# A graph kernel whose first layer runs in four stages instead of five, with maximum, weights, attention and norm of a panel in one turn

## The chip, the cores and the metric

The kernel runs on one core of a Trainium2 chip. Five engines work side by side, each through its own queue of instructions: PE (TensorE, matmuls), DVE (VectorE), ACT (ScalarE), POOL (GpSimd) and SP (SyncE, which here only issues DMAs). They wait for each other through semaphores. The metric is the device time of one execution, in microseconds.

## The reference

The input is a node table x (4096 x 128, f32) and an adjacency matrix of 4096 x 4096 f32 zeros and ones, 64 MB, in which an entry is one with probability 0.000488, about two in a row. Two graph layers follow each other, each with a residual and a layer norm:

```python
mask = (A + I) > 0
Wh = (H @ W.T).reshape(n, 4, 32)                  # 4 heads
e = leaky_relu(score_l[:, :, None] + score_r.T[None])   # slope 0.2
alpha = softmax(where(mask, e, -inf), axis=2)
x = layernorm(x + elu(einsum('nhm,mhd->nhd', alpha, Wh)))          # layer 1

d = (A + 2 I).sum(1);  A_norm = (A + 2 I) / sqrt(d_i d_j)
x = layernorm(x + relu((A_norm @ x) @ W1.T + b))                    # layer 2
```

## The kernel before

The 4096 rows are 32 tiles of 128 rows; four tiles make a **panel**, and there are eight panels. The adjacency comes in 64 loads of 1 MB, eight to a panel, which SP issues into a ring of eight slots; a slot is free again when TensorE has packed it. Since a row has few ones, the kernel doesn't multiply by the matrix: it finds the positions of the ones (the edges), hands them out to nine chunks of 128 edges per panel, gathers the table rows of these edges, and sums them by row.

A panel passes through these stages. **words**: TensorE packs the ones of a load into numbers (pack, L395, 16 matmuls a load), ACT copies them out (L616). **find**: DVE extracts the edge keys of every row (L784 to L834) and counts them. **firsts**: TensorE sums the counts (L461). **place**: DVE works out at which place of which chunk each row's edges begin (L845 on, `off_middle`), and from ACT's **distances** (L625, four activations) makes the 0/1 matrices `spread` (L864). **hand_out**: TensorE moves the keys to the edges' places (L484 to L488), and ACT copies them (**edges**, L679). **index**: DVE takes the number of the neighbour out of each key (L874 to L893, tile `idx`). **gather**: POOL issues nine indirect DMAs from the stored table (L350); it waits for `idx_ready` of its panel and for `att_summed` of two panels earlier, whose buffer it overwrites. **slot**: DVE makes 0/1 matrices that lead from an edge to its row (`select`, L317; POOL makes four of the nine) and scores each edge (`by_slot`, L907). **slots**: TensorE sorts the scores by row (L453, 30 matmuls). **greatest**: DVE takes the maximum per row (L924 to L952); TensorE hands it back to the edges (**shifts**, L499). **weigh**: after an exponential on ACT (L670) DVE multiplies the gathered rows (L965, L972). **add_up**: TensorE sums them by row (L511, 30 matmuls, signals `att_summed`). **attend** and **moment** (L986 to L1034): DVE adds the node's own edge, divides, applies elu (with an exponential on ACT, L657), adds the residual, takes mean and variance (ACT L659, L661) and centres. **send** (ACT L644) scales the result and stores it by a DMA in `scaled_rows`, from which layer 2 gathers; **keep** (L651) keeps it in SBUF.

The order of work is written out by hand. Each engine has a function `turn(q)`, and `pipeline` runs it for q = 0 to 11: four turns written out, two rounds of a hardware loop of two turns each, and the last turns written out. In turn q panel q is at find, place and index, panel q-1 at slot, panel q-2 at greatest and weigh, panel q-3 at attend and moment, panel q-4 at send and keep. On DVE, functions written as generators are interleaved: `alternate(a, b)` takes one step of each in turn, `in_turn(a, b)` the one after the other, `later(n, a)` lets a begin n rounds later. When all panels are through, a flag is checked, and layer 2 gathers again (72 indirect DMAs, L350 from `scaled_rows`), sums (L572), multiplies by the weights (L579), norms and stores. While TensorE would have nothing to do in the last turns, `keep_warm(n)` issues n matmuls of 512 columns whose result nobody reads (L442).

## Time and profile before

| | us |
|---|---|
| median of 3 runs (least, most) | 378.75 (378.67, 380.48) |
| the profiled execution, and its span | 381.54, 379.7 |
| busy PE, DVE, POOL, ACT | 236.3 (62%), 222.1 (58%), 169.5 (45%), 116.1 (31%) |
| chain that ended last | DMA 29%, PE 19%, POOL 17%, DVE 14%, no visible wait 13% |
| mean granted clock of TensorE | 0.72 |

Busy time is an average over three stretches that look quite different: the adjacency stream (up to about half of the span), the last panels after it, and layer 2. The words of panels 0, 1, 2 and 7 start at 37.85, 60.62, 82.40 and 199.18 us. A wait in the profile is idle time of an engine ahead of an instruction, with the engine or DMA that ended it; a window names its start and end, an engine's busy time with the number of instructions, the mean granted clock, the busy share of the DMA engines and what they moved.

### The profile page before, as it was taken

The page shows a single profiled execution, that of the slowest core. Times are in us where ns is not written, and L with a number is a line of the kernel's source. Part 1 is how long each engine was busy: PE and PEld are TensorE (multiplying, and loading weights), DVE is VectorE, ACT ScalarE, POOL GpSimd, SP SyncE. Part 2 cuts the span into 40 slices and gives each one's busy share as a digit, 9 for nine tenths or more (in the row PEclk, how much of TensorE's full clock was granted, in tenths as well). Part 3 has the DMA queues.
Part 4 walks back from the last instruction along what each step waited for, and adds up shares of the span by engine and source line. Part 5 has one row for each costly group of instructions (what it writes and reads, how often), then busy time and mean ns, then how long its engine had stood idle before and what let it go on. Part 6 is the DMA issues. An engine that isn't in the chain of part 4 may idle for free.

```text
span 379.7 us, 7977 instructions
## 1 busy us (share of the span) xinstructions
PE 236.3 (62%) x2674; PEld 198.0 (52%) x2674; DVE 222.1 (58%) x964; ACT 116.1 (31%) x309; POOL 169.5 (45%) x180
## 2 busy tenths in 40 slices
PE   6996233167394855948558198780566977769630
PEld 2895132166393845938548095550354755547430
DVE  2232525547769798788988987647324665434330
ACT  3142131211213514435135344044312432433211
POOL 0000005738128275283753838200677777777600
PEclk9998555555576665766758589786689698988955
DMA  7999999999999999999931213000123133332201
GB/s 230 427 420 314 419 420 427 396 425 415 391 401 416 417 413 395 420 414 401 404 111 44 51 37 83 6 28 24 38 51 82 51 82 84 76 82 75 77 1 32
DMA packets 28387, 86.19 MB, mean 227 GB/s; under 512 B 4034, under 2 KB 16835, under 8 KB 20163
## 3 DMA queue, kind: packets, MB, share of 16 engines
q1 hardware_dynamic: 10418, 69.44, 44.8%
q0 software_dynamic: 4608, 9.74, 9.6%
q10 hardware_dynamic: 13330, 6.62, 6.2%
q8 instruction: 16, 0.26, 0.3%
q14 instruction: 15, 0.12, 0.1%
HBM read 79.37 MB, written 6.42 MB: 226 GB/s over the span
## 4 chain that ended last, share of the span: by engine, by line
DMA 29%; PE 19%; POOL 17%; DVE 14%; issue 13%; ACT 2%; ACTq 1%; DVEq 1%; SPq 1%; POOLq 0%
DMA s_ring<-adj_cols 18%; POOL s_gathered L350 17%; DMA s_gathered<-scaled_rows,s_idx 6%; PE s_ps_att L511 5%; DMA s_gathered<-table_rows,s_idx 4%; PE s_ps_att L572 2%; PE s_ps_att L432 2%; PE s_ps_words L442 1%; DMA s_w_sb<-w_t 1%; DVE s_top L785 1%; PE s_ps_edge L423 1%; PE s_ps_slot L453 1%; DVE s_spread L864 1%; PE s_ps_slot L423 1%; DVE s_stats L1021 1%
## 5 line engine op out<-in xcount | busy, mean ns | idle before, releaser
L350 POOL DMA_INDIRECT s_gathered<-table_rows,s_idx x72 | 70.4, 977 | 139.2 <-DMA table_rows<-s_table 59.2
L350 POOL DMA_INDIRECT s_gathered<-scaled_rows,s_idx x72 | 69.8, 969 | 49.4 <-DVE s_idx L1073 27.8
L395 PE MATMUL s_ps_words<-s_pack_w,s_ring 128*128 128x9 bf16 x1024 | 32.5, 168 | 34.1 <-DMA s_ring<-adj_cols 32.3
L395 PEld LDWEIGHTS s_ps_words<-s_pack_w,s_ring 128*128 128x128 bf16 x1024 | 29.6, 102 | 38.7 <-DMA s_ring<-adj_cols 33.9
L572 PE MATMUL s_ps_att<-s_select,s_gathered 128*128 128x256 f32 (+1 forms) x144 | 33.2, 383 | 20.0 <-DMA s_gathered<-scaled_rows,s_idx 20.0
L572 PEld LDWEIGHTS s_ps_att<-s_select,s_gathered 128*128 128x128 f32 x144 | 26.4, 211 | 28.7 <-DMA s_gathered<-scaled_rows,s_idx 25.6
L511 PE MATMUL s_ps_att<-s_gathered,s_select 128*128 128x132 f32 x240 | 39.1, 337 | 1.0 <-DVE s_gathered L972 1.0
L511 PEld LDWEIGHTS s_ps_att<-s_gathered,s_select 128*128 128x128 f32 x240 | 37.7, 247 | 2.0 <-DVE s_gathered L972 2.0
L453 PE MATMUL s_ps_slot<-s_by_slot,s_select 128*128 128x64 f32 x240 | 31.9, 298 | 2.3 <-DVE s_by_slot L907 2.3
L453 PEld LDWEIGHTS s_ps_slot<-s_by_slot,s_select 128*128 128x128 f32 x240 | 31.4, 215 | 2.5 <-issue 2.5
L317 POOL TENSOR_SCALAR s_select<-s_cst,s_edge_data 128x256 f32<-128x256 f32 (+1 forms) x32 | 29.2, 928 | 0.3
L442 PE MATMUL s_ps_words<-s_row_data,s_ones_w 128*128 128x512 bf16 x100 | 28.5, 438 | 0.0
L625 ACT ACTIVATE s_distance<-s_cst,s_off_middle 128x512 f16<-128x512 f32 (+1 forms) x32 | 20.2, 683 | 21.9 <-DVE s_off_middle L845 21.9
L484 PE MATMUL s_ps_edge<-s_row_data,s_spread 128*128 128x22 bf16 (+1 forms) x120 | 12.2, 182 | 18.8 <-DVE s_spread L864 18.8
L317 DVE TENSOR_SCALAR s_select<-s_cst,s_all_row 128x256 f32<-128x256 f32 (+1 forms) x72 | 19.1, 348 | 7.6 <-PE s_ps_att L572 7.6
L499 PE MATMUL s_ps_slot<-s_shift_parts,s_spread 128*128 128x4 bf16 x240 | 7.5, 166 | 23.7 <-DVE s_shift_parts L944 23.7
L484 PEld LDWEIGHTS s_ps_edge<-s_row_data,s_spread 128*128 128x128 bf16 x120 | 10.5, 106 | 19.2 <-issue 14.9
L499 PEld LDWEIGHTS s_ps_slot<-s_shift_parts,s_spread 128*128 128x128 bf16 x240 | 7.0, 102 | 24.9 <-DVE s_shift_parts L944 24.6
L1073 DVE COPY s_idx<-s_all_idx 128x9 int32<-128x9 int32 (+1 forms) x8 | 1.4, 172 | 29.6 <-DMA s_gathered<-scaled_rows,s_idx 29.6
L1085 DVE SCALAR_TENSOR_TENSOR s_att<-s_ps_first,s_dis,s_bias_sb 128x128 f32<-128x128 f32 x32 | 9.0, 341 | 15.3 <-PE s_ps_first L579 15.3
L442 PEld LDWEIGHTS s_ps_words<-s_row_data,s_ones_w 128*128 128x128 bf16 x100 | 11.3, 115 | 12.6 <-issue 5.9
L579 PE MATMUL s_ps_first<-s_w_sb,s_agg_cols 128*128 128x128 f32 x64 | 12.8, 363 | 5.5 <-ACT s_agg_cols L715 5.5
(149 smaller groups left out, 466.5 us busy)
## 6 DMA issues: line engine op xcount, KB each, us to landing
s_ring<-adj_cols SPq DMA_DIRECT2D x64, 1024.0 KB, 7.8
table_rows<-s_table ACTq DMA_DIRECT2D x4, 544.0 KB, 13.4
scaled_rows<-s_scaled ACTq DMA_DIRECT2D x8, 256.0 KB, 2.5
out<-s_result ACTq DMA_DIRECT2D x8, 256.0 KB, 2.4
s_gathered<-table_rows,s_idx POOLq DMA_INDIRECT x72
s_gathered<-scaled_rows,s_idx POOLq DMA_INDIRECT x72, 2.5
s_cst<-consts SPq DMA_DIRECT2D x1, 213.0 KB, 2.5
s_w_sb<-w ACTq DMA_DIRECT2D x1, 64.0 KB
```

Source lines behind the costliest of these rows:

```text
L317: eng.tensor_scalar(select[:, half, c, 0:hi - lo], cst[:, C_ROWS + lo:C_ROWS + hi], row, None, ALU.is_equal)\
L350: pool.indirect_dma_start(out=gathered[:, half, c, 0:width], out_offset=None, in_=source, in_offset=bass.IndirectOffsetOnAxis(ap=idx[:, ha ...
L395: ins = nc.tensor.matmul(ps_words[:, bank, place * GROUP:(place + 1) * GROUP], lhsT=values[:, b, j * P:(j + 1) * P, 1], rhs=pack_w[:], sta ...
L442: nc.tensor.matmul(ps_words[:, 0, :], lhsT=ones_w[:], rhs=row_data[:].rearrange("p t s -> p (t s)")[:, 0:BANK], start=True, stop=True)
L453: ins = nc.tensor.matmul(slot_out[:, j, :], lhsT=select_cols(half, c, j), rhs=by_slot[:, c, :, :].rearrange("p s h -> p (s h)"), start=(c ...
L484: nc.tensor.matmul(edge_out[:, c, :], lhsT=rows, rhs=row_data[:, t, 0:TAKEN], start=(j == TILES_OF[c][0]), stop=True, skip_group_check=True)
L499: ins = nc.tensor.matmul(shift_out[:, c, :], lhsT=spread_cols(half, c, j), rhs=shift_parts[:, j, k * HEADS:(k + 1) * HEADS], start=(j == T ...
L511: ins = nc.tensor.matmul(att_out[:, j // 2, j % 2, :], lhsT=select_cols(half, c, j), rhs=gathered[:, half, c, 0:D + HEADS], start=(c == WI ...
L572: ins = nc.tensor.matmul(out_cols[:, cols], lhsT=gathered[:, half, c, 0:D], rhs=select[:, half, c, 0:len(TILES_OF[c]) * P], start=False, s ...
L579: ins = nc.tensor.matmul(lin_out[:, j * D:(j + 1) * D], lhsT=agg_cols[:, j * P:(j + 1) * P], rhs=w1_sb[:], start=True, stop=True)
L625: nc.scalar.activation(distance[:, j, 0:(hi - lo) * P], cst[:, C_EDGES + lo * P:C_EDGES + hi * P], ACT.Abs, bias=off_middle[:, j:j + 1]).t ...
L1085: nc.vector.scalar_tensor_tensor(out=a[:, j:j + 1, :], in0=lin_out[:, j * D:(j + 1) * D].unsqueeze(1), scalar=dis[:, one(TILES * p + j)], ...
```

## The change

`pipeline` goes; every engine's turns are written as plain Python loops, so all instructions stand one behind the other, in layer 2 too, where their order stays. In the first layer, four stages take the place of five:

- **DVE**, turn q. Before: find(q) interleaved with attend and moment of q-3 and greatest of q-2; then place(q) with weigh(q-2); then slot(q-1); then index(q). After: find(q), the centring of q-3 (now a function of its own, `centre`), greatest and weigh of q-2, and place(q), all interleaved; then slot(q-1); then attend and moment of q-2 interleaved with index(q).
- **PE**, turn q. Before: slots(q-3), four packs of q, firsts(q-1), shifts(q-3), two packs, hand_out(q-1), two packs, add_up(q-3). After: firsts(q), two packs of q+1, shifts(q-2), two packs, add_up(q-2), hand_out(q), one pack, slots(q-1), three packs. hand_out also waits for all of DVE's find and place. Of the warming matmuls of the last panel 14 stand ahead of slots, 8 between slots and shifts, 4 ahead of add_up; before, 14 stood between slots and shifts and 4 behind shifts.
- **ACT**, turn q. Before: words(q), send and keep of q-4, the exponential of elu and the deviation of q-3, the self edge of q-2, the first distance of q, the edge exponential of q-2, the other distances, root_degree, edges(q). After: all distances of q, send(q-3), self edge and edge exponential of q-2, keep(q-3), edges(q), root_degree, elu's exponential of q-2, words(q+1), deviation(q-2).
- **POOL** keeps its order.

The core of the diff:

```diff
 PE
-                if 3 in now:
-                    slots(q - 3, past)
-                some(range(0, 4))
-                if 1 in now:
-                    firsts(q - 1)
-                if 3 in now:
-                    shifts(q - 3, past)
-                some(range(4, 6))
-                if 1 in now:
-                    hand_out(q - 1, past)
-                some(range(6, LOADS))
-                if 3 in now:
-                    add_up(q - 3, past)
+                firsts(q)
+                some(range(0, 2))
+                if q >= 2:
+                    shifts(q - 2, half)
+                some(range(2, 4))
+                if q >= 2:
+                    add_up(q - 2, half)
+                hand_out(q, half)
+                some(range(4, 5))
+                if q >= 1:
+                    slots(q - 1, past)
+                some(range(5, LOADS))
...
+            shifts(PANELS - 2, 0)
+            add_up(PANELS - 2, 0)
+            keep_warm(14)
+            slots(PANELS - 1, 1)
+            keep_warm(8)
+            shifts(PANELS - 1, 1)
+            keep_warm(4)
+            add_up(PANELS - 1, 1)
 hand_out
+                pe.wait_ge(vec_find, FIND * q + FIND)
+                pe.wait_ge(vec_place, PLACE * q + PLACE)
                 pe.wait_ge(spread_ready, TILES * q + TILES)
 ACT
+                distances(q, range(TILES))
+                if q >= 3:
+                    send(q - 3, past)
+                if q >= 2:
+                    self_edge(q - 2, half)
+                    edge_probs(q - 2)
+                if q >= 3:
+                    keep(q - 3, past)
+                edges(q, half)
+                root_degree(q)
+                if q >= 2:
+                    elu_exp(q - 2, half)
+                if q + 1 < PANELS:
+                    words(q + 1)
+                if q >= 2:
+                    deviation(q - 2)
 DVE
-                alternate(*([find(q, half)] if 0 in now else []),
-                          *([later(1, in_turn(attend(q - 3, past), later(1, moment(q - 3, past))))]
-                            if 3 in now else []),
-                          *([later(6, greatest(q - 2, half))] if 2 in now else []))
-                alternate(*([place(q, half)] if 0 in now else []),
-                          *([weigh(q - 2, half)] if 2 in now else []))
-                alternate(*([slot(q - 1, past)] if 1 in now else []))
-                alternate(*([index(q, half)] if 0 in now else []))
+                alternate(find(q, half),
+                          *([later(1, centre(q - 3))] if q >= 3 else []),
+                          *([in_turn(greatest(q - 2, half), weigh(q - 2, half))] if q >= 2 else []),
+                          later(6, place(q, half)))
+                alternate(*([in_turn(pick(q - 1, past), slot(q - 1, past))] if q >= 1 else []))
+                alternate(*([in_turn(attend(q - 2, half), moment(q - 2, half))] if q >= 2 else []),
+                          later(2, index(q, half)))
+            alternate(centre(PANELS - 3), greatest(PANELS - 2, 0))
+            alternate(weigh(PANELS - 2, 0))
+            alternate(pick(PANELS - 1, 1), in_turn(attend(PANELS - 2, 0), moment(PANELS - 2, 0)))
+            alternate(in_turn(centre(PANELS - 2), slot(PANELS - 1, 1), greatest(PANELS - 1, 1), weigh(PANELS - 1, 1),
+                              attend(PANELS - 1, 1), moment(PANELS - 1, 1), centre(PANELS - 1)))
```

How the order of instructions moves, first on VectorE in the middle of the program, before: `by_slot` is the end of slot, `edge_pos` to `idx` are the index.

```order
L907 TENSOR_TENSOR s_by_slot<-s_edge_mask,s_gathered 128x576
L909 TENSOR_TENSOR s_edge_s<-s_edge_data,s_gathered 128x36
L910 SCALAR_TENSOR_TENSOR s_other<-s_edge_data,s_cst,s_edge_key 128x9
L915 SCALAR_TENSOR_TENSOR s_edge_s<-s_edge_s 128x36
L874 TENSOR_TENSOR s_edge_pos<-s_cst,s_edge_data 128x9
L877 TENSOR_TENSOR s_edge_mask<-s_cst,s_edge_pos 128x144
L882 TENSOR_TENSOR s_edge_keys<-s_edge_data,s_edge_mask 128x144
L886 TENSOR_REDUCE s_edge_key<-s_edge_keys 128x9
L890 TENSOR_SCALAR s_edge_pos<-s_edge_key 128x9
L893 TENSOR_SCALAR s_idx<-s_edge_pos 128x9
```
The index follows slot at once. After, in a turn of the middle, from the division (`quotient`) on, behind slot and the first half of attend:

```order
L1014 RECIPROCAL s_quotient<-s_quotient 128x16
L1017 TENSOR_TENSOR s_att<-s_att,s_quotient 128x512
L1028 SCALAR_TENSOR_TENSOR s_att_exp<-s_att_exp,s_x_sb 128x512
L884 TENSOR_TENSOR s_edge_pos<-s_cst,s_edge_data 128x9
L1032 SCALAR_TENSOR_TENSOR s_att<-s_att,s_att_exp 128x512
L887 TENSOR_TENSOR s_edge_mask<-s_cst,s_edge_pos 128x144
L1036 BN_STATS s_stats<-s_att 128x6 x4
L892 TENSOR_TENSOR s_edge_keys<-s_edge_data,s_edge_mask 128x144
L1041 BN_AGGR s_moments<-s_stats 128x2 x4
L896 TENSOR_REDUCE s_edge_key<-s_edge_keys 128x9
L900 TENSOR_SCALAR s_edge_pos<-s_edge_key 128x9
L903 TENSOR_SCALAR s_idx<-s_edge_pos 128x9
```
The norm's last steps (`att_exp` is elu, `stats` and `moments` the variance) now alternate with the steps of the index, and `idx` stands behind them all.

On ScalarE before, in one turn of the middle, from elu's exponential (`att_exp`) to the edges (`edge_data`); `edge_p` is the exponential of the edges' scores:

```order
L657 ACTIVATE s_att_exp<-s_att 128x512
L659 ACTIVATE s_log_var<-s_moments,s_eps 128x4
L661 ACTIVATE s_rstd<-s_log_var 128x4
L664 ACTIVATE s_self_prob<-s_row_max 128x16
L625 ACTIVATE s_distance<-s_cst,s_off_middle 128x384
L670 ACTIVATE s_edge_p<-s_edge_s 128x36
L625 ACTIVATE s_distance<-s_cst,s_off_middle 128x512 x3
L630 ACTIVATE s_log_deg<-s_degree,s_eps 128x4
L632 ACTIVATE s_dis<-s_log_deg 128x4
L679 ACTIVATE s_edge_data<-s_ps_edge 128x198
```
The edge exponential stands behind one of the four distances. After, from the distances to the edges:

```order
L610 ACTIVATE s_distance<-s_cst,s_off_middle 128x384
L610 ACTIVATE s_distance<-s_cst,s_off_middle 128x512 x3
L636 ACTIVATE s_scaled<-s_att,s_off_mean_dis,s_rstd_dis 128x128 x4
L640 DMA scaled_rows<-s_scaled 128x4x128
L660 ACTIVATE s_self_prob<-s_row_max 128x16
L666 ACTIVATE s_edge_p<-s_edge_s 128x36
L646 ACTIVATE s_hidden<-s_att,s_off_mean,s_rstd 128x128 x4
L655 ACTIVATE s_edge_data<-s_ps_edge 128x198
```
It stands behind all four distances, the send of another panel (`scaled` and its DMA) and the self edge.

On TensorE before, from the last packs (`ps_words`) of a turn over the attention sum (`ps_att`) to the slots (`ps_slot`) of the next; the register instructions belong to the hardware loop:

```order
L395 MATMUL s_ps_words<-s_pack_w,s_ring 128x9 x32
L509 ISA
L511 MATMUL s_ps_att<-s_gathered,s_select 128x132 x3
L509 REGISTER_ALU
L511 MATMUL s_ps_att<-s_gathered,s_select 128x132 x4
L509 REGISTER_ALU
L511 MATMUL s_ps_att<-s_gathered,s_select 128x132 x8
L448 REGISTER_ALU
L453 MATMUL s_ps_slot<-s_by_slot,s_select 128x64 x15
```
The slots follow the attention sum at once. After, behind the attention sum, from the last rows of hand_out (`ps_edge`) on:

```order
L473 MATMUL s_ps_edge<-s_row_data,s_spread 128x22
L475 MATMUL s_ps_edge<-s_row_data,s_spread 128x22
L477 MATMUL s_ps_edge<-s_row_data,s_spread 128x4
L382 MATMUL s_ps_words<-s_pack_w,s_ring 128x9 x16
L440 MATMUL s_ps_slot<-s_by_slot,s_select 128x64 x15
L382 MATMUL s_ps_words<-s_pack_w,s_ring 128x9 x48
L448 MATMUL s_ps_first<-s_degree_w,s_before_w 128x4
L451 MATMUL s_ps_first<-s_degree_w,s_ones_w 128x3
```
(The trace counts each of these 15 f32 matmuls twice, 30 in all.) Between attention sum and slots now stand hand_out and the pack of one load (16 matmuls), and the packs of three loads follow.

## Rows read from the trace of the kernel before

**Rows 1.** Timeline of ACT, words of panels 2 and 7: start, us, engine, line, operation, tiles, idle before.
```profile
82.40 1.25 ACT L616 ACTIVATE s_words_sb<-s_ps_words 128x504 f32<-128x504 f32 x3 [3.33 <-PE s_ps_words L395]
...
199.18 1.25 ACT L616 ACTIVATE s_words_sb<-s_ps_words 128x504 f32<-128x504 f32 x3 [0.44 <-PE s_ps_words L395]
```
**Rows 2.** Windows of PE over slots, slots, sums: us, busy, PEclk, DMA share, GB/s.
```profile
82.22:88.86 6.64, 6.64 (x37) 0.50 1.02 424
131.91:135.37 3.46, 3.46 (x33) 1.00 1.04 408
104.62:110.56 5.94, 5.94 (x39) 0.60 1.00 397
219.66:224.42 4.76, 4.76 (x38) 0.75 0.18 55
252.16:255.80 3.64, 3.64 (x30) 1.00 0.24 72
```
**Rows 3.** Timeline of POOL: gathers of layer 1, and layer 2's first.
```profile
81.52 1.04 POOL L350 DMA_INDIRECT s_gathered<-table_rows,s_idx  x1 [7.16 <-DVE s_idx L893]
...
168.72 0.94 POOL L350 DMA_INDIRECT s_gathered<-table_rows,s_idx  x1 [0.31 <-issue]
...
235.28 0.94 POOL L350 DMA_INDIRECT s_gathered<-table_rows,s_idx  x1 [0.30 <-issue]
...
267.36 1.73 POOL L350 DMA_INDIRECT s_gathered<-scaled_rows,s_idx  x1 [27.79 <-DVE s_idx L1073]
```
**Rows 4.** Waits: engine, line, what for; us in total, times, longest.
```profile
POOL s_gathered L350 <- PE s_ps_att L511: 53.3, 6, 15.4
```
**Rows 5.** Timeline of DVE: find of panel 1, greatest and weigh of panel 6.
```profile
62.02 0.38 DVE L784 TENSOR_REDUCE s_halves<-s_words_sb 128x8 f32<-128x128 f32 x1 [3.46 <-ACT s_words_sb L616]
...
66.32 0.36 DVE L818 SCALAR_TENSOR_TENSOR s_all_keys<-s_top,s_key_tmp 128x192 f32<-128x192 f32 x1
...
229.41 0.41 DVE L924 TENSOR_TENSOR s_slot_r<-s_ps_slot,s_no_key 128x256 f32<-128x256 f32 x1
...
231.68 0.17 DVE L944 TENSOR_TENSOR s_shift_parts<-s_row_max,s_shift_parts 128x16 bf16<-128x16 f32 x1
...
233.57 1.51 DVE L972 TENSOR_TENSOR s_gathered<-s_gathered 128x384 f32<-128x384 f32 x3
```
**Rows 6.** Timeline of ACT: distances, send and keep.
```profile
50.74 2.45 ACT L625 ACTIVATE s_distance<-s_cst,s_off_middle 128x384 f16<-128x384 f32 x4 [11.63 <-DVE s_off_middle L845]
...
220.06 1.64 ACT L644 ACTIVATE s_scaled<-s_att,s_off_mean_dis,s_rstd_dis 128x128 f32<-128x128 f32 x4
...
222.17 1.65 ACT L651 ACTIVATE s_hidden<-s_att,s_off_mean,s_rstd 128x128 f32<-128x128 f32 x4 [0.47 <-ACT s_scaled L644]
```
**Rows 7.** Timeline of PE: hand_out of panel 7 and the warming matmuls.
```profile
218.44 0.20 PE L484 MATMUL s_ps_edge<-s_row_data,s_spread 128*128 128x22 bf16 x1 [4.29 <-DVE s_spread L864]
...
244.49 5.57 PE L442 MATMUL s_ps_words<-s_row_data,s_ones_w 128*128 128x512 bf16 x14
```
**Rows 8.** Groups by line: the packs; count, busy us, mean ns, idle before.
```profile
L395 PE MATMUL s_ps_words<-s_pack_w,s_ring 128*128 128x9 bf16 x1024 | 32.5, 168 | 34.1 <-DMA s_ring<-adj_cols 32.3
```
**Rows 9.** Timeline of DVE: an index, and two row products behind their gathers.
```profile
80.54 0.17 DVE L893 TENSOR_SCALAR s_idx<-s_edge_pos 128x9 int32<-128x9 f32 x1
...
174.74 0.76 DVE L907 TENSOR_TENSOR s_by_slot<-s_edge_mask,s_gathered 128x576 f32<-128x576 f32 x1 [0.62 <-DMA s_gathered<-table_rows,s_idx]
...
239.27 0.76 DVE L907 TENSOR_TENSOR s_by_slot<-s_edge_mask,s_gathered 128x576 f32<-128x576 f32 x1 [2.93 <-DMA s_gathered<-table_rows,s_idx]
```
**Rows 10.** Timeline of DVE, panel 7's turn: row product, index, attention and norm.
```profile
220.15 0.74 DVE L907 TENSOR_TENSOR s_by_slot<-s_edge_mask,s_gathered 128x576 f32<-128x576 f32 x1
...
222.72 0.17 DVE L893 TENSOR_SCALAR s_idx<-s_edge_pos 128x9 int32<-128x9 f32 x1
224.46 0.23 DVE L992 TENSOR_TENSOR s_quotient<-s_self_prob,s_ps_att 128x8 f32<-128x8 f32 x2 [0.61 <-PE s_ps_att L511]
...
229.73 0.37 DVE L1026 BATCH_NORM_AGGREGATE s_moments<-s_stats 128x2 f32<-128x6 f32 x4
```

174 lines of the change are left out of this document (83 added, 91 removed).

## The prediction

> **What bounds the kernel now.** I read the page first, then the waits, then windows of TensorE, then the timeline of each engine round one panel, from the stream's middle (50 to 200 us) and from the tail.
>
> No engine is busy for more than 62% of the span, so a chain of waits sets the time, and it has three stretches. The words of a panel (ACT L616, the first thing made of a loaded panel) start at 82.40 for panel 2 and at 199.18 for panel 7 [rows 1]: 116.8 us for five turns, 23.36 each. In the windows inside that stretch the DMA engines are full, share 1.00 to 1.04 at 397 to 424 GB/s, and in those behind it 0.18 and 0.24 [rows 2]. So until the words of panel 7 the adjacency stream is the bound, and the stages keep up with it. From the words of panel 7 to the first gather of layer 2, at 267.36 [rows 3], 68.2 us pass in which the last panels drain through the stages. From there to the end of the span (379.7) is layer 2, 112.3 us, whose order the change keeps.
>
> What is near the bound besides the stream: GpSimd's gather waited 53.3 us, in six waits of up to 15.4, for the attention sum of two panels earlier [rows 4]. The granted clock of TensorE moves as well: the same 30 slot matmuls take 6.64 us at 0.50 and 3.46 at 1.00; the 30 attention matmuls 5.94, 4.76 and 3.64 at 0.60, 0.75 and 1.00 [rows 2].
>
> **The change part by part.** Maximum, weights, attention and norm of panel q-2 now share a turn with the keys of panel q. That saves a turn of latency, but ties into one cycle per turn work that lay side by side. I add up two cycles; the longer of them and the stream's own pace sets the turn.
>
> Cycle A goes through TensorE, from words(q) to words(q+1). DVE's find, four key extractions, goes from 62.02 to 66.32 with little beside it, 4.3 us; greatest, now interleaved with it, is 2.4 by itself (229.41 to 231.68 + 0.17) [rows 5]. I take 4.9 up to the distances' input, since most of greatest comes after the point where place begins; the ends are 4.3 and 6.7. Then ACT: all four distances 2.45 (before, the edge exponential slipped in behind the first of them), and the send of panel q-3, 220.06 to 222.17, 2.1 with its DMA issue, ahead of the exponentials for which DVE's weigh waits [rows 6]. Two short exponentials: 0.4, an estimate; a 128-column one is 1.64/4 = 0.41 [rows 6], so 0.8 at most. Weigh's first batch: 0.7, a third of 1.51 with a short operation of 0.17 ahead [rows 5]. The attention sum: 5.4, between 5.94 and 4.76; the ends are 3.64 and 5.94 [rows 2]. Behind it on TensorE's queue stand, in order, hand_out (218.44 to 219.66, 1.2) [rows 7, 2], one load's pack, the slots of q-1, three more packs. A pack is 32.5/64 = 0.51 [rows 8], so 2.0 for four; the slots 3.46, with 6.64 as the other end [rows 2]. Words: 1.25 [rows 1]. Handing over between engines, five times: 1.0, an estimate, with 0 and 4.0 as ends; the one that the rows show, from the end of an index (80.54 + 0.17) to its gather at 81.52, is 0.8 [rows 9, 3]. Sum: 4.9 + 2.45 + 2.1 + 0.4 + 0.7 + 5.4 + 1.2 + 2.0 + 3.46 + 1.25 + 1.0 = 24.9.
>
> hand_out's two new waits, for all of find and place, cost nothing in this sum: both are done before the weights are, and the waits stand behind the attention sum. Were it earlier, the pack behind it would wait too.
>
> Cycle B goes through the gather, from by_slot(q-1) to by_slot(q) on DVE. Before, by_slot to the index of the next panel is 220.15 to 222.72, 2.57 [rows 10]. Now attention and norm of q-2 are interleaved with that index, and the index comes last: from 224.46 to 229.73 + 0.37 they take 5.6 [rows 10]; the first sum (L986), ahead of 224.46, I count at nothing, since as much falls into the gaps between the index's own links. So 2.57 + 5.64 = 8.2. Index to first gather 1.0 (80.54 to 81.52) [rows 9, 3]. The ninth gather starts eight steps later, each 0.94 with 0.31 between [rows 3], 10.0. From the last one's start to the row product: 6.0 under the stream (168.72 to 174.74, where DVE waited for the DMA), 4.0 after it (235.28 to 239.27) [rows 3, 9]. Sum: 25.2; with 4.0 for the landing, 23.2.
>
> So the wait of rows 4 goes, since the sum of q-2 is ready a turn earlier, and what is late instead is the index: it reaches GpSimd 5.5 us later against its own by_slot. The cycles share DVE's queue, so the turn is that of the longer one or a little more if they meet badly, a little less where the landing meets a thinner stream: I take 25.0. Five turns give 125.0; in the first of them nothing is sent, I take 1.0 off, half of the send, since cycle B still holds the turn. 124.0 - 116.8 = **+7.2** on the words of panel 7.
>
> Tail. (1) Words to index of panel 7: before 222.72 - 199.18 = 23.5 [rows 10, 1]; now 1.5 (words) + 11.3 (find, place, distances) + 4.8 (attention sum ahead of hand_out) + 6.4 (edges, attention interleaved) = 24.0, where 11.3 and 6.4 are estimates put together from the rows of cycles A and B: **+0.5**. (2) Index to by_slot of panel 7: before 239.27 - 222.72 = 16.6 [rows 9, 10]. Now maximum, weights, attention and norm of panel 6 stand ahead of by_slot, 2.4 + 3.8 (behind send and keep of panel 5, 1.64 + 0.47 + 1.65) + 4.8 + 7.1 (the 5.6 above and an estimated 1.5 for first sum and centring) = 18.1 [rows 5, 6, 2, 10]: **+1.5**. (3) Fourteen warming matmuls between the last slots and shifts took 5.57 [rows 7]; now eight do, 3.2: **-2.4**. Together -0.4. The straight-line code that replaces the hardware loops is nothing: the gap between gathers is 0.31 inside the loop and 0.30 in the drain, which was written out before too [rows 3]; the ends are 0.3 less and 0.3 more a turn.
>
> Total: +7.2 - 0.4 = **+6.8**. The profiled execution took 381.54 and would take 388.3; it lies 2.8 above the median of the runs, 378.75, and the difference carries over: **385.6**.
>
> The rows show the slots at a granted clock of 0.50, the level of 1.2 GHz, in one place and at 1.00, 2.4 GHz, in the other [rows 2]. The Trainium skill, "TensorE: Matmul & The Clock Gate", section "Part 1: The HAM clock gate (the "warmup" mystery)", has the array throttled by default and released by activity. In the new order only hand_out and one load's pack, both of narrow matmuls, lie between attention sum and slots. If the rule counts these as little activity, the slots take 6.64; by the row at 131.91 they take 3.46. That result is the third rival.
>
> **Rivals.**
> 1. Faster: the gather that no longer waits pays off. It decides if the attention sum runs at full clock (3.64 for 5.4, cycle A 23.1) and the landing eases to 4.0 because the gathers no longer bunch (cycle B 23.2). At 23.2 a turn: 116.0 - 116.8 = -0.8; tail -0.4, and 1.1 more as the last sums run at 3.64 for 4.76. -2.3: **376.5**. For it: 53 us of waiting really go. Against: the landing was 6.0 where the share was 1.0, and a faster turn brings that share back.
> 2. No change: each cycle is 1 us shorter than I have it (landing 5.0, attention sum 4.4, one hand-over less). 24.0 a turn, 120.0 less 1.0 = 119.0: +2.2, tail -0.4 - 1.1: +0.7, **379.5**. For it: the estimated terms (hand-overs, interleaving, weights) have ends further apart than that. Against: both cycles must be short at once, and they share few terms.
> 3. Much slower: the slots fall to half clock. Cycle A is 24.9 + 3.2 = 28.1. In three of five turns 9.5 on top of the forecast: **395**. For it: 82.22, where the clock was 0.50 in the midst of the stream. Against: the attention sum, 30 matmuls of 132 columns, ends only 1.7 us ahead of them (1.2 + 0.51).
> 4. That the change does nothing because the stream holds the time: then the words stay at 199.2 and only the tail's -0.4 is seen, 378.4. The stream leaves room of only 23.4 a turn against cycles of 24.9 and 25.2, so this asks for what rival 1 asks for; it is counted there and in rival 2.
>
> **How the numbers follow.** Forecast 0.47 at 385.6, its own range 381.5 (turns of 24.2) to 390 (turns of 25.9); faster rival 0.20; no change 0.16; much slower 0.17. About 0.5%, 1.9 us, is what a measurement here can tell from no change. The forecast's range lies wholly above 380.6, so slower is 0.47 + 0.17 = 0.64, faster 0.20, the same 0.16. The range 376 to 394 leaves out the lower half of the faster rival and the upper half of the third.
>
> **What would show it.** In the profile of the changed kernel: words of panels 2 to 7 25.0 apart instead of 23.4, the last at 206; DMA share below 0.95 in the slices up to 200 us and SP waiting for ring slots; GpSimd's gather waiting for the index of DVE instead of the attention sum; the index 8 us behind by_slot; weigh waiting for ACT's exponential some 3 us a turn; layer 2 still 112 us. The forecast is wrong if the words come 23.4 apart (cycles A and B overcounted: rival 1), if the turn is right but the tail from words 7 to the first layer-2 gather is far from 67.8, or if slots take over 6 us (rival 3).

## The result, and the profile after

The changed kernel takes 391.6 us (median of 4 runs, 390.95 to 394.33), the kernel before, timed beside it, 379.62 (378.67 to 381.8): a ratio of 1.0321, 95% interval 1.0251 to 1.0391. So it is slower, as forecast, but by 12.0 us where the forecast had 6.8. Runs more than 1.5% above the fastest run of their kernel count as slow and are left out of every ratio here, and a ratio is an estimate with its interval, not the quotient of two medians. The profiled executions differ by 9.8 (391.36 against 381.54), their spans by 9.6 (389.3 against 379.7). The profiled execution before lies 1.9 above its median, the one after at its own.

The change falls into the three stretches of the prediction: the five turns, the tail (the last panels draining through the stages) and layer 2. First the timeline of ACT after, the words of panels 2 and 7 (start, us, engine, line, operation, idle before), against [rows 1]:

```profile
81.59 1.25 ACT L601 ACTIVATE s_words_sb<-s_ps_words 128x504 f32<-128x504 f32 x3 [8.23 <-PE s_ps_words L382]
...
205.24 1.25 ACT L601 ACTIVATE s_words_sb<-s_ps_words 128x504 f32<-128x504 f32 x3 [2.93 <-PE s_ps_words L382]
```

and on POOL the first gather of layer 2, against the last of [rows 3]:

```profile
278.02 1.81 POOL L340 DMA_INDIRECT s_gathered<-scaled_rows,s_idx  x1 [31.84 <-DVE s_idx L1096]
```

Five turns take 205.24 - 81.59 = 123.65 in place of 116.78 (+6.9), the tail 278.02 - 205.24 = 72.78 in place of 68.18 (+4.6), layer 2 389.3 - 278.02 = 111.3 in place of 112.3 (-1.1); the words of panel 2 come 0.8 earlier. Together +9.6, the difference of the spans.

The waits after (engine, line, what for: us in all, times, longest) show what has taken the place of [rows 4]:

```profile
POOL s_gathered L340 <- DVE s_idx L903: 114.2, 7, 53.5
...
DVE s_gathered L980 <- ACT s_edge_p L666: 16.8, 8, 3.0
...
DVE s_by_slot L922 <- DMA s_gathered<-table_rows,s_idx: 9.2, 4, 3.7
...
PE s_ps_slot L440 <- DVE s_by_slot L922: 6.5, 3, 5.4
```

POOL no longer waits for the attention sum; it waits for the index (53.5 of it once, at the start, for panel 0). The other six of these waits come to 60.7; before, 53.3 for the attention sum and 7.2 for an index made 60.5, so these waits are as long as before, only for something else. VectorE waits in each turn for ScalarE's exponential. In the tail TensorE waits 5.4 for by_slot. The timeline of DVE round panel 7 shows both the turn and the tail, against [rows 9, 10]:

```profile
197.84 0.76 DVE L922 TENSOR_TENSOR s_by_slot<-s_edge_mask,s_gathered 128x576 f32<-128x576 f32 x1 [0.66 <-DMA s_gathered<-table_rows,s_idx]
...
205.81 0.17 DVE L903 TENSOR_SCALAR s_idx<-s_edge_pos 128x9 int32<-128x9 f32 x1
...
229.69 0.17 DVE L903 TENSOR_SCALAR s_idx<-s_edge_pos 128x9 int32<-128x9 f32 x1
...
242.10 0.23 DVE L1007 TENSOR_TENSOR s_quotient<-s_self_prob,s_ps_att 128x8 f32<-128x8 f32 x2 [4.39 <-PE s_ps_att L500]
...
249.59 0.75 DVE L922 TENSOR_TENSOR s_by_slot<-s_edge_mask,s_gathered 128x576 f32<-128x576 f32 x1
...
257.16 0.42 DVE L939 TENSOR_TENSOR s_slot_r<-s_ps_slot,s_no_key 128x256 f32<-128x256 f32 x1 [6.34 <-PE s_ps_slot L440]
```

The index stands 8.0 behind by_slot (197.84 to 205.81). In the tail the last by_slot comes 19.9 behind the last index (229.69 to 249.59), 16.6 before. It has no wait of its own: attend, moment and centre of panel 6 stand ahead of it in VectorE's queue, and those waited until 242.10 for panel 6's attention sum. Windows of PE over the sums (us, busy, PEclk, DMA share, GB/s), against [rows 2], show why that sum was late. The granted clock is a share of 2.4 GHz:

```profile
223.93:227.47 3.54, 3.54 (x36) 1.00 0.02 5
235.51:242.07 6.56, 6.56 (x31) 0.54 0.22 53
...
250.49:257.12 6.63, 6.63 (x31) 0.50 0.14 42
256.92:260.54 3.62, 3.62 (x16) 0.50 0.00 0
```

The slots of panel 7's turn ran at a granted clock of 1.00 (2.4 GHz); the attention sum of panel 6 at 235.51, behind waits of 4.9 and 2.2 us, at 0.54, and the last slots at 250.49, behind a wait of 5.4, at 0.50, the level of 1.2 GHz. The eight warming matmuls at 256.92 took 3.62 there.

One sign that the prediction named did not come: the DMA engines stay full, with a share of 1.01 to 1.02 in the first four of the five turns (in the fifth the stream ends, before as after). Two waits, SP's for a packed ring slot and TensorE's for a load, before:

```profile
SPq L327 <- PE s_ps_words L395: 8.7, 1, 8.7
```

```profile
PE s_ps_words L395 <- DMA s_ring<-adj_cols: 32.3, 19, 2.8
```

and after:

```profile
SPq L317 <- PE s_ps_words L382: 14.2, 4, 8.7
```

```profile
PE s_ps_words L382 <- DMA s_ring<-adj_cols: 17.3, 11, 2.3
```

The rows of SP's loads (nanoseconds of an issue, then start of the first and of the last), before:

```profile
L329 SPq DMA_DIRECT2D s_ring<-adj_cols x64: 328/333/2952, 5.8 to 184.8; - x64
```

and after:

```profile
L319 SPq DMA_DIRECT2D s_ring<-adj_cols x64: 328/333/3227, 5.1 to 184.2; - x64
```

SP waited for a packed ring slot 14.2 us in place of 8.7, and its last load was issued at 184.2, where before it was at 184.8. TensorE waited 17.3 us for loads in place of 32.3. So the turns got longer without the stream getting longer: eight ring slots hold a whole panel, and the stages fell further behind the loads.

### The profile page after: what moved, and what is told of

Read it like the earlier page. It is cut to its first block, busy times and chain, and to the rows that moved or that the text cites. A ratio compares the mean times of both kernels' runs of the same rounds, so it can differ in the third digit from the quotient of the medians.

```text
span 389.3 us, 7406 instructions
## 1 busy us (share of the span) xinstructions
PE 238.7 (61%) x2664; PEld 201.2 (52%) x2664; DVE 213.7 (55%) x964; ACT 114.9 (30%) x309; POOL 170.5 (44%) x180
## 4 chain that ended last, share of the span: by engine, by line
DMA 22%; PE 21%; DVE 20%; POOL 17%; issue 9%; ACT 6%; ACTq 2%; POOLq 0%; DVEq 0%; SPq 0%
POOL s_gathered L340 17%; DMA s_ring<-adj_cols 10%; DMA s_gathered<-scaled_rows,s_idx 6%; PE s_ps_att L500 6%; DMA s_gathered<-table_rows,s_idx 5%; PE s_ps_slot L440 4%; PE s_ps_att L559 3%; PE s_ps_att L419 2%; ACT s_distance L610 1%; DVE s_stats L1036 1%; DVE s_att L1012 1%; DVE s_select L304 1%; DVE s_att_exp L1028 1%; DMA s_w_sb<-w_t 1%; DVE s_att L1017 1%
## 5 line engine op out<-in xcount | busy, mean ns | idle before, releaser
L340 POOL DMA_INDIRECT s_gathered<-scaled_rows,s_idx x72 | 69.9, 971 | 53.5 <-DVE s_idx L1096 32.4
L500 PE MATMUL s_ps_att<-s_gathered,s_select 128*128 128x132 f32 x240 | 44.2, 366 | 24.2 <-DVE s_gathered L987 24.1
L500 PEld LDWEIGHTS s_ps_att<-s_gathered,s_select 128*128 128x128 f32 x240 | 42.6, 275 | 25.3 <-DVE s_gathered L987 25.3
L382 PE MATMUL s_ps_words<-s_pack_w,s_ring 128*128 128x9 bf16 x1024 | 32.3, 168 | 18.8 <-DMA s_ring<-adj_cols 17.3
L440 PE MATMUL s_ps_slot<-s_by_slot,s_select 128*128 128x64 f32 x240 | 34.5, 312 | 6.5 <-DVE s_by_slot L922 6.5
L440 PEld LDWEIGHTS s_ps_slot<-s_by_slot,s_select 128*128 128x128 f32 x240 | 33.5, 227 | 7.1 <-issue 7.1
L429 PE MATMUL s_ps_words<-s_row_data,s_ones_w 128*128 128x512 bf16 x90 | 25.0, 428 | 0.0
L448 PE MATMUL s_ps_first<-s_degree_w,s_before_w 128*128 128x4 bf16 x8 | 1.5, 187 | 33.0 <-DVE s_degree_w L800 33.0
L601 ACT ACTIVATE s_words_sb<-s_ps_words 128x504 f32<-128x504 f32 (+1 forms) x24 | 10.0, 491 | 33.2 <-PE s_ps_words L382 33.2
L1096 DVE COPY s_idx<-s_all_idx 128x9 int32<-128x9 int32 x8 | 1.4, 173 | 29.6 <-DMA s_gathered<-scaled_rows,s_idx 29.6
L655 ACT ACTIVATE s_edge_data<-s_ps_edge 128x198 f32<-128x198 f32 x8 | 2.7, 336 | 50.1 <-PE s_ps_edge L477 50.1
L794 DVE TENSOR_REDUCE s_halves<-s_words_sb 128x8 f32<-128x128 f32 x8 | 3.0, 376 | 22.9 <-ACT s_words_sb L601 22.9
```

The source lines that it names most:

```text
L340: pool.indirect_dma_start(out=gathered[:, half, c, 0:width], out_offset=None, in_=source, in_offset=bass.IndirectOffsetOnAxis(ap=idx[:, ha ...
L382: ins = nc.tensor.matmul(ps_words[:, bank, place * GROUP:(place + 1) * GROUP], lhsT=values[:, b, j * P:(j + 1) * P, 1], rhs=pack_w[:], sta ...
L429: nc.tensor.matmul(ps_words[:, 0, :], lhsT=ones_w[:], rhs=row_data[:].rearrange("p t s -> p (t s)")[:, 0:BANK], start=True, stop=True)
L440: ins = nc.tensor.matmul(slot_out[:, j, :], lhsT=select_cols(half, c, j), rhs=by_slot[:, c, :, :].rearrange("p s h -> p (s h)"), start=(c ...
L500: ins = nc.tensor.matmul(att_out[:, j // 2, j % 2, :], lhsT=select_cols(half, c, j), rhs=gathered[:, half, c, 0:D + HEADS], start=(c == WI ...
L601: nc.scalar.activation(words_sb[:, lo:hi], ps_words[:, bank, 0:hi - lo], ACT.Copy)\
```

## The experiments

Eleven runs follow, ten of edited kernels and one of the kernel before. The table gives the stretches of each profiled execution, worked out from the rows as above, and the median of the timed runs with the ratio to the kernel before in the same call.

| kernel | words of panel 2 | five turns | tail | span | median, ratio (95%) |
|---|---|---|---|---|---|
| before | 82.40 | 116.8 | 68.2 | 379.7 | 379.62 |
| before, second profile | 81.30 | 116.0 | 71.8 | 380.0 | 381.81 (one run) |
| before, written out | 81.53 | 113.9 | 71.7 | 377.3 | 377.42, 0.9949 (0.9910 to 0.9989) |
| the same with a new drain | 84.48 | 114.1 | 68.2 | 377.5 | 376.87, 0.9944 (0.9908 to 0.9981) |
| changed | 81.59 | 123.7 | 72.8 | 389.3 | 391.6, 1.0321 (1.0251 to 1.0391) |
| index first | 82.33 | 127.7 | 76.1 | 398.1 | 401.72, 1.0585 (1.0520 to 1.0650) |
| exponential early | 83.86 | 122.7 | 71.2 | 390.2 | 390.1, 1.0258 (1.0197 to 1.0320) |
| both of these | 82.92 | 119.8 | 74.0 | 388.6 | 389.98, 1.0257 (1.0195 to 1.0319) |
| index in elu's wait | 86.80 | 121.3 | 72.9 | 392.5 | 392.32, 1.0308 (1.0228 to 1.0388) |
| exponential early, index in elu's wait | 83.85 | 113.9 | 69.0 | 378.6 | 378.89, 0.9963 (0.9924 to 1.0003) |
| changed, drain kept warm | 82.89 | 124.6 | 65.4 | 384.9 | 386.33, 1.0199 (1.0132 to 1.0266) |
| changed, slot(7) earlier | 83.81 | 121.4 | 68.0 | 384.5 | 387.24, 1.0244 (1.0168 to 1.0320) |
| all four edits | 82.95 | 114.1 | 60.8 | 367.8 | 370.56, 0.9817 (0.9742 to 0.9891) |

The kernel before alone spread from 376.61 to 384.57 over 17 runs of one call, so a single profiled execution says little below 2 us; the start (words of panel 2) by itself moved by up to 5.2 us among the nine four-stage kernels of the table, which do the same up to there, and the five turns by 3, as three executions with the turns of the changed kernel show (123.7, 124.6 and 121.4).

**The code's form alone.** The five stages and their order stay; the loops are written out.

```diff
-            for q in range(peeled):
...
-            with eng.Fori(peeled // 2, PANELS // 2) as u:
...
+            for q in range(PANELS + stages - 1):
+                turn(q, q % 2, [k for k in range(stages) if 0 <= q - k < PANELS])
```

> The kernel before with its five stages and their order untouched, only the hardware loops of both layers written out as straight-line code. Theory (the turn's two cycles and the tail made the change slower, the code's form is nothing): same time as before within 1 us, words of panel 2 to words of panel 7 still 116 to 117.5 us, layer 2 112 us. Rival (the written-out code costs or gains by itself): the words of panel 7 or layer 2 move by 2 us or more, as in the changed kernel, whose layer 2 took 111.3 in place of 112.3 and whose turns were 24.7 in place of 23.4.

The ratio is 0.9949: some 2 us faster, more than the 1 us that the theory allowed, and where the rival begins. The turns (113.9 against 116.8 and 116.0 in two profiles of the loop) and layer 2 (110.1 against 112.3 and 110.9) are both a little shorter. The Trainium skill, "Runtime: NRT & Kernel Launch", section "Instruction fetch mechanics", says that a taken branch breaks the sequential prefetch of instructions where its target lies outside the current two-page window, and gives this as one reason to unroll. The sign of this run agrees, but that the fetch is the cause is not shown here. If the written-out code gives as much in the new order, that order costs some 14 us (391.6 against 377.42, an estimate from two calls) and not the 12 seen.

**The two cycles, each shortened by itself, then both.** First VectorE: the index ahead of attend and moment.

```diff
-                alternate(*([in_turn(attend(q - 2, half), moment(q - 2, half))] if q >= 2 else []),
-                          later(2, index(q, half)))
+                alternate(index(q, half))
+                alternate(*([in_turn(attend(q - 2, half), moment(q - 2, half))] if q >= 2 else []))
```

> The changed kernel with one edit on VectorE: the index of panel q first, then attend and moment of q-2 behind it, in place of the two interleaved. Theory (two cycles per turn of nearly one length, one through TensorE and one through the gather): the index comes 5 us earlier behind by_slot, VectorE's wait for the gather's DMA (3.65 us in the longest turn) goes, but cycle A holds: turns of 24 to 24.8, words of panel 7 1 to 3 us earlier, total 388.5 to 391. Rival 1 (the gather's cycle alone sets the turn): turns fall to 23.4 or less, words of panel 7 6 us earlier, total 385 or less. Rival 2 (cycle A alone): nothing moves, 391.5.

None of the three ranges held: it is 10 us slower than the changed kernel. The waits of this run:

```profile
DVE s_edge_pos L884 <- ACT s_edge_data L655: 26.0, 8, 5.6
```

The index needs the edges, which come from hand_out, which stands behind the attention sum on TensorE. With the index at the head of VectorE's queue it waited 26 us there in all, and attend, moment and the next find waited behind it. VectorE's wait for the gather's DMA did go, to 0.3 in all, as the theory had it. This points to a third cycle, which I had not added up and which the later runs test: attention sum, hand_out, edges, then on VectorE all that stands behind the index, find, weights, attention sum.

Then ScalarE: the exponential behind two distances and ahead of send.

```diff
-                distances(q, range(TILES))
-                if q >= 3:
-                    send(q - 3, past)
+                distances(q, [0, 1])
                 if q >= 2:
                     self_edge(q - 2, half)
                     edge_probs(q - 2)
+                distances(q, [2, 3])
                 if q >= 3:
+                    send(q - 3, past)
                     keep(q - 3, past)
```

> The changed kernel with one edit on ScalarE: self edge and edge exponential of q-2 stand behind two of the four distances and ahead of the other two and of send; keep follows send. VectorE's wait for the exponential (3.0 us a turn) should fall below 0.7 and the attention sum start some 2.5 us earlier. Theory (two cycles of nearly one length): the gather's cycle holds, turns of 24.3 to 25, words of panel 7 0 to 2 us earlier; total 388.5 to 391.5. Rival 1 (the gather's cycle alone): nothing moves. Rival 2 (cycle A alone sets the turn): turns fall by 2.5 us to 22.7, the stream's own pace, words of panel 7 6 us or more earlier, total 384 or less.

The turns took 122.7 in all, which is not told apart from the changed kernel's 121.4 to 124.6; turns and total lie in the theory's range, while the words of panel 7 came 1.3 later and not earlier, behind a start that was 2.3 later. This run's waits:

```profile
DVE s_by_slot L922 <- DMA s_gathered<-table_rows,s_idx: 24.0, 6, 6.9
```

The wait for the exponential fell from 16.8 to 1.4, and the 15 us came back as a wait for the gather (24.0, where the changed kernel had 9.2). So cycle B holds the turn when A is shortened.

> Both edits, the index first on VectorE and the edge exponential early on ScalarE, in the changed kernel. Theory (both cycles have to be shortened before the turn gets shorter): turns of 22.7 to 23.4, so the words of panel 7 at 198 to 200 as in the kernel before, 6 us earlier; the tail keeps its 72.8, so 382 to 385.5 in all. Rivals: if one cycle alone set the turn, this is no better than the run with that cycle's edit alone; if the turn is set by something that neither edit touches (TensorE's clock, ring slots), words of panel 7 stay past 203.

The turns fell to 119.8, 3.8 below the changed kernel's profile and less than the 6 expected, and the words of panel 7 came at 202.75. The total is above the theory's range, as the tail is 74.0 as well. VectorE's wait for the edges is the same as with the index first alone, 26.0 in all.

**The third cycle.** The index stands neither first nor last: behind the product of L1017, in the time in which VectorE waits for elu's exponential, and ahead of the norm.

```diff
-                alternate(*([in_turn(attend(q - 2, half), moment(q - 2, half))] if q >= 2 else []),
-                          later(2, index(q, half)))
+                alternate(*([in_turn(attend(q - 2, half), later(5, moment(q - 2, half)))] if q >= 2 else []),
+                          later(1, index(q, half)))
```

Alone, with ScalarE as in the changed kernel:

> The changed kernel with one edit on VectorE: the index of q in the wait for elu's exponential, ahead of the norm. ScalarE's order and the tail are those of the changed kernel. Theory (three cycles; the one through the late edge exponential is left): the wait for the gather's DMA goes, VectorE still waits 3 us a turn for the exponential, turns of 24 to 24.8, words of panel 2 to 7 119.5 to 123 us (changed kernel 123.7), total 387 to 390. Rival (the index's place alone made the turn long): 114 to 116.5 us as with both edits, total 380 to 383.

```profile
DVE s_gathered L980 <- ACT s_edge_p L666: 16.1, 7, 3.0
```

The turns took 121.3, within the theory's range, and VectorE still waits for the exponential. The total of 392.3 lies above the range. In the profiled execution (394.36) the words of panel 2 came at 86.80, 5.2 later than in the changed kernel. The edit had no part in that, since it acts from turn 2 on; POOL's first gather had to wait for the node table to be stored:

```profile
61.75 1.09 POOL L340 DMA_INDIRECT s_gathered<-table_rows,s_idx  x1 [61.24 <-DMA table_rows<-s_table]
```

In the changed kernel it started at 53.97, as soon as its index was there. The first by_slot here waited 7.8 for this gather, which is all of VectorE's waiting for the gather's DMA. Why the other three executions (390.9 to 393.1) also lie above 390 stays open.

With the exponential early as well:

> The changed kernel with both edits of the turn (edge exponential early on ScalarE, index in the wait for elu's exponential on VectorE) and its own tail. Theory (turn and tail are two separate losses): words of panel 2 to 7 113 to 117 us, tail 70 to 73 us, so total 379 to 382.5, between the 390 of the edge exponential alone and the 370.6 with the tail's edits as well. Rival (the tail's edits gave most of the 20 us by a shorter tail alone): words of panel 2 to 7 119 us or more, total 385 or more.

This is the theory's result in the turn, 113.9; the total is 378.9 and the tail 69.0, 1 us shorter than its range. VectorE's wait for the edges, 26.0 with the index first, has gone with the index behind the product:

```profile
DVE s_edge_pos L884 <- ACT s_edge_data L655: 6.1, 4, 5.2
```

The three kernels read: exponential alone 122.7, index alone 121.3, both 113.9. Neither alone is clear of the spread, since the other cycle then holds; together they take 9.7 off, and the change's whole loss in the turn is gone. TensorE waits for loads again, 30.3 us in all (17.3 in the changed kernel, 32.3 before), so the stream sets the turn once more. The place of the index is the third cycle's part: with the exponential early the turns take 119.8 with the index first and 113.9 with it in elu's wait.

**The tail.** TensorE's queue alone, more warming matmuls:

```diff
+            keep_warm(21)
             shifts(PANELS - 2, 0)
+            keep_warm(9)
             add_up(PANELS - 2, 0)
-            keep_warm(14)
+            keep_warm(35)
             slots(PANELS - 1, 1)
             keep_warm(8)
```

> The changed kernel with warming matmuls alone changed, in the drain behind the stream: 21 ahead of shifts(6), 9 between shifts(6) and add_up(6), 35 in place of 14 between add_up(6) and slots(7). Theory (the tail is 5 us longer than forecast because TensorE idled and two sums ran at half clock): add_up(6) 3.6 to 4.2 in place of 6.56, slots(7) 3.5 in place of 6.63, tail from words 7 to the first gather of layer 2 66 to 68 in place of 72.8; total 385 to 387.5. Rival (VectorE's order, which puts by_slot(7) behind the whole of panel 6, sets the tail whatever the clock): the sums get shorter, but the tail stays at 71 or more, total 390.

Windows of PE over the attention sum of panel 6 and the last slots of this run:

```profile
237.72:241.36 3.64, 3.64 (x31) 1.00 0.26 58
249.51:253.04 3.53, 3.53 (x31) 1.00 0.25 74
```

Both at full clock; the tail is 65.4, 7.4 shorter, a little more than the two sums' 2.9 + 3.1 and a little below its range. The theory holds. VectorE's queue alone, slot(7) ahead of attend and moment of panel 6:

```diff
-            alternate(pick(PANELS - 1, 1), in_turn(attend(PANELS - 2, 0), moment(PANELS - 2, 0)))
-            alternate(in_turn(centre(PANELS - 2), slot(PANELS - 1, 1), greatest(PANELS - 1, 1), weigh(PANELS - 1, 1),
-                              attend(PANELS - 1, 1), moment(PANELS - 1, 1), centre(PANELS - 1)))
+            alternate(in_turn(pick(PANELS - 1, 1), slot(PANELS - 1, 1)))
+            alternate(in_turn(attend(PANELS - 2, 0), moment(PANELS - 2, 0)))
+            alternate(in_turn(centre(PANELS - 2), greatest(PANELS - 1, 1), weigh(PANELS - 1, 1),
+                              attend(PANELS - 1, 1), moment(PANELS - 1, 1), centre(PANELS - 1)))
```

> The changed kernel with one edit in VectorE's tail: slot(7) ahead of attend, moment and centre of panel 6 in place of behind them; TensorE's queue is untouched. Theory of the order: by_slot(7) comes when its gather has landed, at idx(7) + 15 in place of + 19.9; since attend and moment of panel 6 then stand ahead of greatest(7), and slots(7) still run at half clock, the tail gets 3 to 4 us shorter, 69 to 70, total 387.5 to 389. Rival (clock alone): attend and moment of panel 6 are only moved behind, nothing is won, tail 72 to 73, total 391.5.

DVE in the drain of this run:

```profile
243.81 0.76 DVE L922 TENSOR_TENSOR s_by_slot<-s_edge_mask,s_gathered 128x576 f32<-128x576 f32 x1 [6.14 <-DMA s_gathered<-table_rows,s_idx]
...
252.27 0.42 DVE L939 TENSOR_TENSOR s_slot_r<-s_ps_slot,s_no_key 128x256 f32<-128x256 f32 x1
```

by_slot now comes with its gather, and the maximum of panel 7 at 252.27 in place of 257.16 with the words of panel 7 at the same place (205.21); the tail is 68.0, 4.8 shorter, 1 us more than expected. The slots, close behind the 14 warming matmuls, ran from 245.48 in 3.53 and not at half clock as I had expected, but the tail did not gain by that: they ended at 249.01, and VectorE took up the maximum only at 252.27, without a wait, when the norm of panel 6 was done. So both explanations are true: the clock costs 7.4 us of the tail and the order 4.8. They don't add up: the next kernel, with both kinds of edit in another arrangement, has a tail of 60.8 where the two edits of the turn alone had 69.0, 8.2 shorter and not 12.2.

**All of it.** The two edits of the turn and both of the tail (warming matmuls 21, 9, 24, 8; slot(7) between attend and moment of panel 6):

> Changed kernel with the edge exponential early on ScalarE, as before, with the index in VectorE's wait for elu's exponential (behind the product of L1017, ahead of the norm), and with both edits of the tail (warming matmuls 21, 9, 24, 8; slot(7) between attend and moment of panel 6). Theory after the first runs (three cycles: through TensorE's sum to the words, through the gather, and through VectorE's own queue, where the index waits for the edges with attend and the next find behind it): idx 5.5 to 6 us behind by_slot, turns 22.7 to 23.5, words of panel 7 at 198 to 201; tail 65 to 67; total 377 to 381. Rival (two cycles, index as early as possible is best): turns no shorter than the 24.0 with both edits, words of panel 7 at 203 or later.

370.56 us, 0.9817 of the kernel before (0.9742 to 0.9891), and faster than any other kernel here; it lies below the range expected, mostly because the tail is 60.8 where I had 65 to 67 (the words of panel 7 came at 197.07, 1 us below their range, and layer 2 took 110.0 for 112). The turns sum to 114.1, with one of them 26.5 long. The windows of PE over that turn's attention sum and slots, and over the slots of the next turn:

```profile
138.19:144.59 6.40, 6.40 (x43) 0.56 1.03 365
146.92:153.23 6.31, 6.31 (x37) 0.53 1.02 420
171.16:174.70 3.54, 3.54 (x43) 1.00 1.01 416
```

Slots near half clock in the middle of the stream, as the third rival had them: they took 6.31 in place of 3.54, 2.8 us more. It happened once in five turns here and in none of the five of the changed kernel; in the two runs with its turns and another tail one of five was in between, 4.73 at 0.70 and 4.46 at 0.77.

**The five stages with a better drain.** In the written-out kernel before, TensorE adds up panel 5 ahead of hand_out(7), warmed, with 3 and 8 warming matmuls round the last slots.

```diff
+                if q == PANELS:
+                    slots(q - 3, past)
+                    firsts(q - 1)
+                    pe.wait_ge(words_summed, WBANKS * PANELS)
+                    keep_warm(22)
+                    shifts(q - 3, past)
+                    add_up(q - 3, past)
+                    hand_out(q - 1, past)
+                    return
...
```

> The kernel before, written out, with an edit of TensorE's queue in the drain alone: in the first turn after the stream 22 warming matmuls stand behind firsts(7), then shifts(5), then add_up(5) ahead of hand_out(7) in place of behind it; in the last turn 3 warming matmuls ahead of slots(7) and 8 in place of 14 behind. Theory (the last gather of layer 1 waits for add_up(5), and slots(7) at half clock hold the rest): gather(7) starts 2 us earlier against words 7, slots(7) take 3.5 in place of 6.2, the tail falls from 71.7 to 65.5 to 67.5 us, total 371.5 to 374. Rival (the drain is bound by the index or by VectorE): the tail stays at 70 or more, total 376.5 to 377.5.

The wait went as meant, POOL's last gather of layer 1 now waits for the index:

```profile
223.85 1.03 POOL L344 DMA_INDIRECT s_gathered<-table_rows,s_idx  x1 [5.02 <-DVE s_idx L896]
```

The gather started 25.3 behind the words of panel 7 in place of 28.0, and the last slots took 3.5, both as expected. The profiled tail fell from 71.7 to 68.2, which is neither the theory's range nor the rival's, and the median, 376.87 against 377.42, lies in the rival's: this spread can't tell the two apart. TensorE waited 3.0 us for VectorE's maximum behind the last slots, which speaks for the rival, a drain bound by VectorE. Since the tail of the unchanged kernel was 68.2 in one profile and 71.8 in another, the 3.5 may be chance. Inconclusive.

**The kernel before, once more.**

> The kernel before, unchanged, for a second profile of it. The first profiled execution took 381.54 where the runs lie at 378 to 380. If that one execution was long by its stream, the words of panel 7 come here some 2 us earlier than 116.8 after those of panel 2 and the tail stays at 68.2; if by its start, words of panel 2 come earlier than 82.4; if by the clock in the drain, the tail is 66 or less.

381.81, with turns of 116.0 and a tail of 71.8. The start is 1.1 earlier and the turns 0.8 shorter, the tail 3.6 longer, so none of the three explanations accounts for the first profile: it was no outlier, the kernel before takes 377 to 385.

The tail differs mostly by the clock. The attention sum of panel 5 took 5.77 at a granted clock of 0.62, where the first profile had 4.76 at 0.75, and the last slots 6.63 at 0.50, where it had 4.53 at 0.76. So 68.2 was a short tail for this kernel; the written-out one had 71.7. How the loss is shared between turns and tail depends on it: against the first profile the changed kernel loses 6.9 in the turns and 4.6 in the tail, against the second 7.7 and 1.0, against the written-out kernel 9.7 and 1.1.

## Why the prediction was right or wrong

The direction was right, the size was not: +6.8 forecast, +12.0 measured. Step by step:

- **The turn.** Forecast 25.0, five turns 124.0; measured 24.7 and 123.65, so +6.9 for +7.2. That the two differ by so little is in part luck, since against the other profiles of the five-stage order the turns cost 7.7 (with the loops) and 9.6 to 9.7 (written out). The signs came too: the index 8.0 behind by_slot (8.2 worked out), POOL waiting for the index, 3 us a turn for the exponential. The runs confirm cycles A and B: shortened one at a time they give nothing clear of the spread, together 9.7. But the sum left out a cycle, hand_out to edges to index to find through VectorE's queue, which the run with the index first brought to light; in the changed kernel it did not set the turn (VectorE waited 7.0 for the edges there, 26.0 with the index first).
- **What the longer turn does to the stream.** I expected a DMA share below 0.95. It stayed above 1.0 while the stream ran, and the last load was issued 0.6 us earlier than before. The words of panel 7 came late all the same, because the stages fell behind the loads.
- **The tail: the step that failed.** Forecast 67.8, measured 72.8: +4.6 for -0.4. The prediction itself named a tail far from 67.8 as a sign of being wrong. Term (1), +0.5, was +0.9. Term (2), by_slot(7) behind idx(7), +1.5, was +3.3: I had the attention sum of panel 6 at 4.8, the value of a sum in the stream's last turn; it ran at 6.56, at a granted clock of 0.54. Term (3), -2.4 for six warming matmuls fewer, was +0.3 from by_slot(7) to the gather of layer 2 (28.1 before, 28.4 after). From the end of the last slots to shifts 3.2 passed in place of 5.2, so the fewer matmuls did save 2.0, though the eight that were left took 3.62 in place of the 3.2 worked out; but the slots themselves took 6.63 in place of 4.53, and their clock was a term that I had put at nothing. I took the clock's fall into account in the stream (third rival), where this execution had none, and forgot it in the drain, where TensorE waits. More warming matmuls alone took the tail to 65.4, VectorE's order alone to 68.0. The prediction cites the Trainium skill, "TensorE: Matmul & The Clock Gate", section "Part 1: The HAM clock gate (the "warmup" mystery)", for an array throttled until activity releases it; the drain agrees: 6.63 at 0.50 behind 5.4 us of waiting, 3.53 at 1.00 behind 35 warming matmuls.
- **The base of the tail.** 68.2 came from one profile, whose last slots ran at 0.76. In the second they ran at 0.50 and the tail was 71.8. From that base the same three terms give 71.4, 1.4 below what was measured, since the slow slots are then in the base. So a part of the miss of 5.0 is the clock of the one profile that I started from.
- **The offset.** I took 2.8 off the profiled sum because the three runs shown lay lower. In the three later calls the kernel before had medians of 379.4, 380.6 and 380.7 (17, 17 and 13 runs), so the profiled execution lay only 0.8 to 2.1 above them: 0.7 to 2.0 of the offset was the spread of three runs. Without it the forecast is 388.3.
- **The loops.** Taken as nothing, with 1.5 us either way over five turns; written out alone they gained 0.5%, about 2 us. This went against the sum and may be hidden in it: layer 2 was 1.1 shorter than in the first profile of the kernel before, though not than in the second (110.9).
- **hand_out's new waits.** Nothing, as forecast: in the trace after, its first matmul starts at 222.79, before the attention sum's end at 222.95. They were not taken out by themselves.
- **The rivals.** The faster one was not met at all: the 53 us for the attention sum went, but 60.7 for the index took their place (7.2 before). No change was not met either. The third rival's price, slots of over 6 us, was paid in the tail and not in a turn.

## What to carry to other kernels

When stages are put into one turn, add up every cycle that passes through in-order queues, also those that an instruction makes which only waits at the head of a queue; shortening one of several cycles of nearly one length shows nothing until the next is shortened as well. A drain is not a turn: price its matmuls at the clock that TensorE has after the waits ahead of them, and fill these waits. The changed order was a loss of 3.2% as written and, with four short edits in its queues, a gain of 1.8%, so a structure should not be judged by one order of its instructions. Nor is the gain all the structure's: the five stages written out, with a better drain, gave 0.6% in the same call. The two have turns of equal length, 114.1, and differ in the tail, 60.8 against 68.2, and the five-stage drain was not worked over as far.

## What the runs showed of the hardware

The same 30 slot matmuls took 3.5 or 6.6 us by what TensorE did before: 6.63 at 0.50 in the drain behind a wait of 5.4, 3.53 at 1.00 behind 35 warming matmuls. The drain of one and the same kernel was 68.2 us in one profile and 71.8 in another. Of these 3.6, the attention sum of panel 5 started 1.0 later behind the words of panel 7 and took 1.0 longer, the last slots took 2.1 longer, and the warming matmuls behind them gave 0.5 back. In the kernel with all four edits one turn took 26.5 among turns of 21.2 to 23.6. There the attention sum already ran at 0.56, then the row product waited 4.36 us for its gather, and the slots behind ran at 0.53; which of these brought the others about is not shown.
